# Six blocks merged into two in an eight-layer float32 network on one core

**Profile.** How to read it: one execution, slowest core, us unless ns; L and a number is a source line. 1 busy time by engine, 2 the same in 40 slices (tenths; PEclk the granted TensorE clock), 3 DMA queues, 4 the chain that set the end, 5 groups by cost and what they waited for, 6 DMA issues and landing times. The chain is left out here.

```text
span 2357.6 us, 30457 instructions
## 1 busy us (share of the span) xinstructions
PE 2278.5 (97%) x10960; PEld 1839.4 (78%) x10960; DVE 1178.1 (50%) x2058; ACT 989.7 (42%) x2598; POOL 852.1 (36%) x696
## 2 busy tenths in 40 slices
PE   7999999999999998999999998989999999998999
PEld 5888888888888876777977775667888888886887
DVE  6332323232332348996144445667666666666322
ACT  5534344343434336554365555544443334433000
POOL 3332232313232216774033321425544445443341
PEclk9999999999999999999999999999999999999999
DMA  4121111202021003221001001121101111001111
GB/s 155 34 62 37 40 45 32 59 19 72 19 63 37 23 5 113 72 63 41 14 28 28 24 5 70 53 65 41 46 23 35 34 45 46 23 19 42 49 51 38
DMA packets 54252, 104.05 MB, mean 44 GB/s; under 512 B 7392, under 2 KB 8928, under 8 KB 53984
## 3 DMA queue, kind: packets, MB, share of 16 engines
q1 hardware_dynamic: 51088, 91.20, 12.9%
q0 software_dynamic: 3024, 11.01, 1.5%
HBM read 100.09 MB, written 2.10 MB: 43 GB/s over the span
## 5 line engine op out<-in xcount | busy, mean ns | idle before, releaser
L64 PE MATMUL ps<-all_xn_hi,l_wq_hi 128*128 128x512 f32 x608 | 249.0, 410 | 2.9 <-POOL l_wq_lo L1529 2.7
L64 PE MATMUL ps<-l_wo_hi,l_heads_hi 128*128 128x512 f32 x608 | 248.1, 408 | 2.0 <-DVE l_heads_lo L2173 1.1
L68 PE MATMUL ps<-all_xn_lo,l_wq_hi 128*128 128x512 f32 x608 | 241.0, 396 | 0.0
L67 PE MATMUL ps<-all_xn_hi,l_wq_lo 128*128 128x512 f32 x608 | 240.3, 395 | 0.0
L67 PE MATMUL ps<-l_wo_hi,l_heads_lo 128*128 128x512 f32 x608 | 237.7, 391 | 0.0
L68 PE MATMUL ps<-l_wo_lo,l_heads_hi 128*128 128x512 f32 x608 | 237.4, 390 | 0.0
L774 POOL TENSOR_TENSOR all_h<-all_h,l_recip 128x512 f32<-128x512 f32 x64 | 66.6, 1040 | 323.4 <-DVE l_recip L1040 320.6
L1695 ACT ACTIVATE all_h<-all_h,l_neg_max 128x128 f32<-128x128 f32 x256 | 99.8, 393 | 179.1 <-DVE l_neg_max L1776 179.0
L1030 DVE TENSOR_TENSOR all_h<-ps,l_bias 128x512 f32<-128x512 f32 x64 | 44.2, 690 | 239.9 <-PE ps L841 173.0
L1543 POOL TENSOR_TENSOR l_q<-l_straight,l_crossed 128x512 f32<-128x512 f32 x64 | 83.1, 1298 | 160.0 <-DVE l_crossed L1733 159.3
L64 PEld LDWEIGHTS ps<-all_xn_hi,l_wq_hi 128*128 128x128 f32 x608 | 114.6, 189 | 31.5 <-POOL l_wq_lo L1529 5.6
(11 more groups left out here) (288 smaller groups left out, 5673.3 us busy)
## 6 DMA issues: line engine op xcount, KB each, us to landing
l_stage<-in_l_wq SPq DMA_DIRECT2D x76, 256.0 KB, 2.6
l_stage<-in_l_wo SPq DMA_DIRECT2D x76, 256.0 KB, 2.6
l_stage<-in_l_wv SPq DMA_DIRECT2D x43, 256.0 KB, 2.6
l_stage<-in_l_wk SPq DMA_DIRECT2D x43, 256.0 KB, 2.7
moe_stage<-in_experts SPq DMA_DIRECT2D x32, 256.0 KB, 2.6
glu_w<-in_glu_w POOLq DMA_DIRECT2D x14, 512.0 KB, 3.9
glu_scales<-in_glu_scale SPq DMA_DIRECT2D x7, 512.0 KB, 3.7
glu_stage<-in_glu_w POOLq DMA_DIRECT2D x7, 512.0 KB, 3.9
```

The source lines that it names most:

```text
L64: ins = nc.tensor.matmul(out, wh, xh, start=first, stop=False)
L67: nc.tensor.matmul(out, wl, xh, start=False, stop=False)
L68: return nc.tensor.matmul(out, wh, xl, start=False, stop=last)
```

**Old kernel.**

| | before |
|---|---|
| median time, 3 runs | 2358.34 us (2358.04 to 2360.87) |
| the profiled execution's own time | 2359.35 us |
| its span | 2357.6 us |
| PE busy | 2278.5 us (97%), 10960 matmuls |
| DVE busy | 1178.1 us (50%) |
| ACT busy | 989.7 us (42%) |
| POOL busy | 852.1 us (36%) |
| mean granted TensorE clock | 0.988 |
| bytes moved | 104.05 MB, mean 44 GB/s |

**Reference program.**

```python
x = x + L0_xattn(_layernorm(x), ctx, ...)    # 32 heads of 128, scores inside each batch
x = x + L0_ffn(_layernorm(x), ...)           # gated feed-forward, inner 1792, int4 weights with scales
x = x + L1_xattn(_layernorm(x), ctx, ...)    # 16 heads of 96, 4 of keys
x = x + L1_ffn(_layernorm(x), ...)           # linear with 16 low-rank updates
x = x + L2_xattn(_layernorm(x), ctx, ctx)    # linear attention
x = x + L2_ffn(_layernorm(x), ...)           # low-rank product
x = x + L3_xattn(_layernorm(x), ctx, ctx, mask, ...)   # 32 heads of 128, rotary, mask
x = x + L3_ffn(_layernorm(x), ...)           # 8 experts, the best 2 per token weighted
return x
```

**Patch.** The six blocks become two, called stretches: first attention, swiglu and narrow attention in the one; middle, last attention and experts in the other. The barrier and the clearing of semaphores are left at the end of each stretch alone, so four of the six ends of phases have neither. In their place:

- Loads into places that the phase before used wait for that phase's last projection (products_done). The tiles are laid out anew, so that what is loaded or made early overlaps only what is then unused.
- First attention and last attention turn tiles 0 to 3 for their follower (TurnedAhead, steps I0 to I3) among the last out products (steps O). Their followers, swiglu and experts, then turn only tiles 4 to 7.
- Swiglu starts with gate and up products B0 to B3 and turns tile 4 after them; its weights are loaded in halves, each with its own semaphore. Experts forms the router's logits of the first half before it turns tiles 4 to 7.
- Narrow attention and last attention turn tiles 0 to 3 into four banks, and prepare their first weights (steps Y) ahead of that.
- All eight tiles' statistics are counted on a semaphore, which the follower's second half of the norm waits for.

```diff
@@ -32,18 +32,25 @@
...
+class Stretch:
+
...
+
+    def __init__(self, nc, ctx):
+        self.nc, self.sems = nc, []
+        ctx.callback(self.clear)
+        self.block = ctx.enter_context(nc.Block())
+
+    def clear(self):
+        self.nc.clear_and_free_semaphores(self.sems)
+        self.nc.all_engine_barrier()
+
...
-
-    def __init__(self, nc, ctx, name):
-        self.nc, self.ctx, self.name, self.sems = nc, ctx, name, []
-        ctx.callback(self.clear)
-
-    def clear(self):
-        if self.sems:
-            self.nc.clear_and_free_semaphores(self.sems)
-            self.nc.all_engine_barrier()
+    def __init__(self, nc, ctx, name, stretch=None):
+        self.nc, self.ctx, self.name, self.stretch = nc, ctx, name, stretch
...
@@ -53,8 +60,8 @@
...
     def sem(self, name):
-        self.sems.append(self.nc.alloc_semaphore(f"{self.name}_{name}"))
-        return self.sems[-1]
+        self.stretch.sems.append(self.nc.alloc_semaphore(f"{self.name}_{name}"))
+        return self.stretch.sems[-1]
...
@@ -93,7 +100,8 @@
-    def __init__(self, t, G, half):
+    def __init__(self, t, G, half, after=None):
+        self.after = after
         self.nc, self.G, self.tiles = t.nc, G, range(half * HB, (half + 1) * HB)
...
@@ -103,6 +111,8 @@
...
         nc, G = self.nc, self.G
+        if self.after is not None:
+            v.wait_ge(self.after.stats_made, B)
         for tile in self.tiles:
...
@@ -145,50 +155,77 @@
...
+class TurnedAhead:
+
+
+    def __init__(self, t, G, ahead, banks):
+        self.nc, self.G, self.ahead, self.banks = t.nc, G, ahead, banks
+        self.turned, self.hi_done, self.lo_done = t.sem("ahead_turned"), t.sem("ahead_hi_done"), t.sem("ahead_lo_done")
+
+    def bank(self, n):
+        return self.G.ps[:, self.banks[n], :]
+
+    def cols(self, n):
+        return slice(n * P, (n + 1) * P)
+
+    def tensor(self, pe, n):
+        pe.wait_ge(self.ahead.h_made, n + 1)
+        for c in range(C):
+            col = slice(c * P, (c + 1) * P)
+            last = self.nc.tensor.transpose(self.bank(n)[:, col], self.G.h[:, n, col], self.G.ident[:])
+        last.then_inc(self.turned, 1)
+
+    def scalar(self, a, n):
+        a.wait_ge(self.turned, n + 1)
+        self.nc.scalar.copy(self.G.xn[0][:, :, self.cols(n)], self.bank(n).rearrange("p (c t) -> p c t", c=C)
+                            ).then_inc(self.hi_done, 1)
+
+    def vector(self, v, n):
+        v.wait_ge(self.hi_done, n + 1)
+        self.nc.vector.tensor_tensor(
+            self.G.xn[1][:, :, self.cols(n)], self.bank(n).rearrange("p (c t) -> p c t", c=C),
+            self.G.xn[0][:, :, self.cols(n)].bitcast(F32), ALU.subtract).then_inc(self.lo_done, 1)
+
...
         self.nc, self.G = t.nc, G
-        self.rest = Scales(t, G, 1)
+        self.before, self.rest = G.turned_ahead, Scales(t, G, 1, G.ahead)
         self.odd_made = t.sem("ln_odd_made")
...
         self.rest.vector_moments(v)
-        for tile in range(B):
+        self.rest.vector_scales(v)
+        for odd in (HB + 1, HB + 3):
+            v.wait_ge(self.before.turned, odd - HB + 1)
+            nc.vector.tensor_scalar(G.h[:, odd % HB, :], G.x[:, odd, :], G.mean_var[:, odd, 0:1],
+                                    G.rstd[:, odd:odd + 1], ALU.subtract, ALU.mult).then_inc(self.odd_made, 1)
+        for tile in range(HB, B):
             cols = slice(tile * P, (tile + 1) * P)
-            if tile == 1:
-                self.rest.vector_scales(v)
-            if tile in (2, 4):
-                odd = tile + 3
-                v.wait_ge(self.turned, odd - HB + 1)
-                nc.vector.tensor_scalar(G.h[:, odd % HB, :], G.x[:, odd, :], G.mean_var[:, odd, 0:1],
-                                        G.rstd[:, odd:odd + 1], ALU.subtract, ALU.mult).then_inc(self.odd_made, 1)
-            v.wait_ge(self.hi_done, tile + 1)
+            v.wait_ge(self.hi_done, tile - HB + 1)
             nc.vector.tensor_tensor(
...
         nc, G = self.nc, self.G
-        for tile in range(B):
-            if tile == 1:
-                self.rest.scalar_root(a)
-            if tile in (2, 3):
-                even = 2 * tile
-                a.wait_ge(self.turned, even - HB + 1)
-                self.rest.scalar_normed(a, even)
-            a.wait_ge(self.turned, tile + 1)
+        self.rest.scalar_root(a)
+        for even in (HB, HB + 2):
+            a.wait_ge(self.before.turned, even - HB + 1)
+            self.rest.scalar_normed(a, even)
+        for tile in range(HB, B):
+            a.wait_ge(self.turned, tile - HB + 1)
             cols = slice(tile * P, (tile + 1) * P)
...
     def tensor(self, pe):
-        for i in range(B):
-            if i >= HB:
-                pe.wait_ge(self.odd_made if i % 2 else self.rest.h_made, (i - HB) // 2 + 1)
+        for i in range(HB, B):
+            pe.wait_ge(self.odd_made if i % 2 else self.rest.h_made, (i - HB) // 2 + 1)
             for c in range(C):
...
@@ -200,7 +237,7 @@
 GLU_FIRST = (
-    "R0 X0 X1 X2 X3 B0 X4 B1 B2 B3 B4 X5 B5 B6 B7 B8 X6 B9 B10 B11 B12 B13 B14 X7 B15 S0 B16 B17 M0 B18 B19 B20 H0 "
+    "B0 R0 B1 B2 B3 X4 B4 X5 B5 B6 B7 B8 X6 B9 B10 B11 B12 B13 B14 X7 B15 S0 B16 B17 M0 B18 B19 B20 H0 "
     "B21 B22 S1 B23 M1 B24 B25 B26 S2 B27 H1 B28 B29 B30 B31 M2 H2 S3 D0 W0 D1 ")
...
@@ -225,30 +262,31 @@
...
     STEPS = [s for s in STEPS if s[1] != "W" or s[0] + 1 < NP]
-    assert STEPS.index((0, "R", 0)) < STEPS.index((0, "X", HB - 1))
+    assert STEPS.index((0, "R", 0)) < STEPS.index((0, "X", HB))
     assert all(STEPS.index((0, "X", x)) < STEPS.index((0, kind, n)) for x, kind, n in (
-        (HB - 1, "B", 0), (B - 1, "B", 2 * PER_UNIT), (B - 1, "D", 0)))
+        (B - 1, "B", 2 * PER_UNIT), (B - 1, "D", 0)))
     for kind in "XBSMHDW":
...
     with ExitStack() as ctx:
-        t = Tiles(nc, ctx, "glu")
+        t = Tiles(nc, ctx, "glu", G.stretch)
         w = t.sb("w", [P, W_RING, 2 * D], F32R)
...
         inner = t.pair("inner", [P, 2, I2, TOK])
-        w_in = [t.sem(f"w_in{i}") for i in range(W_RING)]
+        w_in = [[t.sem(f"{side}_in{i}") for side in ("gate", "up")] for i in range(W_RING)]
         scale_in, numbers_in, scales_in = t.sem("scale_in"), t.sem("numbers_in"), t.sem("scales_in")
...
         projected, added = t.sem("projected"), t.sem("added")
-        ahead, rest = Scales(t, G, 0), Scales(t, G, 1)
+        turned_ahead, ahead, rest = G.turned_ahead, Scales(t, G, 0), Scales(t, G, 1, G.ahead)
+        attention_products, G.ahead = G.products_done, ahead
         xn_turned, xn_hi, xn_out = t.sem("xn_turned"), t.sem("xn_hi"), t.sem("xn_out")
-        block = ctx.enter_context(nc.Block())
+        block = G.stretch.block
...
@@ -270,6 +308,7 @@
...
         def _(sp):
+            sp.wait_ge(*attention_products)
             sp.dma_start(gu_scale[:], d["glu_gu_scale"]).then_inc(scale_in, 16)
...
@@ -278,11 +317,13 @@
...
         def _(pool):
-            def load(i):
+            def load(i, side):
+                half = slice(side * D, side * D + D)
                 if i >= W_RING:
                     p, n = i // I2 - W_RING // I2, I2 + i % I2
-                    pool.wait_ge(multiplied, (p * UNITS + n + 1) * PER_UNIT)
-                pool.dma_start(w[:, i % W_RING, :], d["glu_w"][i // I2, i % I2]).then_inc(w_in[i % W_RING], 16)
+                    pool.wait_ge(multiplied, (p * UNITS + n) * PER_UNIT + side * C + C)
+                pool.dma_start(w[:, i % W_RING, half], d["glu_w"][i // I2, i % I2, :, half]
+                               ).then_inc(w_in[i % W_RING][side], 16)
...
@@ -303,9 +344,12 @@
...
+            pool.wait_ge(*attention_products)
             for i in range(W_RING):
-                load(i)
-            load_down(0)
+                load(i, 0)
+                load(i, 1)
+                if i == 1:
+                    load_down(0)
             split_down(0)
...
@@ -318,17 +362,16 @@
...
                     nc.gpsimd.tensor_tensor(a, a, b, ALU.add).then_inc(summed, 1)
-                    if side == 1 and hf == 1 and i + W_RING < I2 * NP:
-                        load(i + W_RING)
+                    if hf == 1 and i + W_RING < I2 * NP:
+                        load(i + W_RING, side)
...
                 if kind == "X":
-                    if n >= HB:
-                        pe.wait_ge(rest.h_made, n - HB + 1)
-                    if n >= OUTS:
-                        pe.wait_ge(xn_out, n - OUTS + 1)
+                    pe.wait_ge(rest.h_made, n - HB + 1)
+                    if n >= HB + OUTS:
+                        pe.wait_ge(xn_out, n - HB - OUTS + 1)
                     for c in range(C):
...
@@ -348,7 +391,7 @@
...
                     if p == 0 and n < OUTS:
-                        pe.wait_ge(xn_out, B)
+                        pe.wait_ge(xn_out, HB)
                     if n == 0:
...
@@ -365,11 +408,13 @@
...
                     rest.scalar_root(a)
+                    a.wait_ge(turned_ahead.turned, 1)
+                    rest.scalar_normed(a, HB)
```

(156 more changed lines are left out.)

22 lines of the change are left out of this document (9 added, 13 removed), and 2 rows, old and new, of the table LAST_FIRST_GROUP.

**After the run.** Faster: a run takes 0.78% less time than it did.

The changed kernel took 2341.33 us (median of 4 runs, 2340.33 to 2342.68) against 2359.61 us before (4 runs): a ratio of 0.9922, 95% interval [0.9908, 0.9936], so 18.3 us faster. The profiled spans are 2338.6 and 2357.6 us, 19.0 us apart.

The account below looks back on a forecast made before the run. TensorE was taken to bound the kernel, losing most around the change where phases meet. Gains of 7 + 7 + 6.5 + 5.5 = 26 us gave 2332 us, range 2324 to 2344.

Parts of the forecast that it names:

- That idle time and low clock at the phase changes are what can be had: Four windows around the removed barriers: 28.3 us idle, and 5.2, 3.5, 5.4 and 3.5 us of clock missing.
- Into narrow and last attention, 7 us each: Nothing should hinder key products there: 7 us each, most of the idle (5.7 and 5.9 us) plus some clock.
- Into swiglu, 6.5 us, with h of tile 4 as the limit: Entry into swiglu: 6.5 of 8.0 us idle gained, little clock; tile 4's h about 5.5 us after the last product.
- Into experts, 5.5 us: Entry into experts: 5.5 of 8.8 us idle gained, little clock; the chain to tile 4 leaves some 3 us idle.
- That turning ahead is worth its place: Among the last out products: turning tiles 0 to 3 there is only moved work, with no gain of its own given.
- The strongest way against it: At four phase ends, early splits or turns delay last out products, losing over 30 us: 2364 us; chance of slower 0.03.

**Why the prediction was right, and which of its terms were off.**

The kernel became 18.3 us faster, from 2359.61 to 2341.33 us. The prediction was 2332 us with a range of 2324 to 2344: the direction and the cause held, and the size was too large by 9 us. Its split of the gain did not hold: it took nearly all of it from idle time and little from the clock, where half came from each.

**The main cause.** The change is faster because four barriers between phases are gone. With the barriers alone put back, the new order and places kept, the kernel took 2365.75 us: 24.4 us more than the change, and 0.25% more than the kernel before. Two things hang on a barrier and lie partly over each other. The larger, by the runs, is that the next phase's loads can't be issued ahead of it: with nothing but those loads held back, the kernel took 2360.46 us, and TensorE waited 7.7 us for the first weights of swiglu and 3.9 to 4.9 us at the other three. The other is that TensorE and the weight splits stand until VectorE has added and counted the last tile: with only this meeting put back and the loads free it took 2353.39 us. Apart they cost 19.1 and 12.1 us, together 24.4. The gain comes half as idle time (79.1 us of the span without a matmul before, 69.6 after) and half as clock (PE busy 2278.5 to 2269.0 us for the same number of matmuls).

The Trainium skill says the same of loads, in "DMA: Bandwidth & Descriptors", section "Rules for kernel authors": issue a transfer early, compute, and wait for its semaphore late. The runs agree: 19.1 us between loads issued ahead of the phase change and loads issued at it.

**That idle time and low clock at the phase changes are what can be had.** Right. The windows around the four changes shrank from 200 us to 179.6 us, by 20.4 us, and nothing else moved by more than 0.9 us. But of the idle time there only 10.0 us went, where the forecast counted on 6.5 and 5.5 us at swiglu and experts and on most of 5.7 and 5.9 us at the two attentions, over 20 us in all. The other 10.2 us are busy time, through the clock, of which the forecast took only a part at the attentions and little elsewhere. That the total came into the range is partly luck: one part was reckoned too high and the other too low.

**Into narrow and last attention, 7 us each.** Last attention gave 5.9 us; only 2.1 of them are idle time, and 3.9 are busy time, as the clock is at 1.00 through its window now, where it was 0.91. Narrow attention gave 4.5 us, 1.6 of them idle time. The forecast said that nothing should stand in the way of the key products; the first of them waits 0.8 us for the low half of a weight, and the value products behind them 2.1 us:

```profile
1086.11 1.65 ACT L2150 CAST l_wk_hi<-l_stage 128x512 fp32r<-128x512 f32 x3
...
1088.13 3.28 SPq L1994 DMA_DIRECT2D l_stage<-in_l_wv  x3
...
1093.11 0.81 ACT L140 ACTIVATE all_h<-all_x,all_shift,all_rstd 128x512 f32<-128x512 f32 x1 [0.50 <-DVE all_shift L133]
1093.83 1.13 ACT L2150 CAST l_wv_hi<-l_stage 128x512 fp32r<-128x512 f32 x2
...
1094.51 1.30 POOL L2010 TENSOR_TENSOR l_wv_lo<-l_stage,l_wv_hi 128x512 fp32r<-128x512 f32 x1 [3.49 <-ACT l_wv_hi L2150]
...
1098.76 0.45 PE L71 MATMUL ps<-l_wv_hi,all_ctx_hi 128*128 128x384 f32 x1 [2.12 <-POOL l_wv_lo L2010]
```

Both are splits that stand late in ScalarE's list. The key weights landed by 1078.4 us, but ScalarE splits them from 1086.11 us, when it has normed tiles 0 to 3. The three places of the staging ring come free only then, so the value weights are asked for from 1088.13 us; each landed 2.6 us after its issue, the first at 1090.7. ScalarE begins to split them at 1093.83, behind the first key product's result and the norm of tile 4, which wait for TensorE and VectorE. GpSimd, which had waited 3.49 us for that, then forms three low halves one after the other, and they end as the value product begins. So the early loads helped here only as far as the engine that takes them up was free. This is read from the trace; no run changed the ring or the place of the splits.

**Into swiglu, 6.5 us, with h of tile 4 as the limit.** The wait for tile 4 is there, 1.8 us, but the chain ahead of it was reckoned too long: tile 4 is turned 3.7 us after the last product, where the forecast had its h at 5.5. The price was too low all the same: 8.7 us were gained. Of idle time 4.4 us went, less than the 6.5 of the forecast; some 4.2 us came from the clock, of which it took little. Where loads come late, the first swiglu product waits 7.7 to 8.2 us for its weights (measured with all else as in the change, or with the barriers back); with early loads TensorE does four products' work in that time and waits less, and the 13.7 us at the lower clock became 3.4 us.

**Into experts, 5.5 us.** This is the term that failed most: it gave 1.3 us. The time from the last out product to the first expert product did fall by 4.9 us, from 20.8 to 15.8 us. But 2.1 us of this are the 16 transposes of tiles 0 to 3, which were only moved, to a place ahead of it where PE is full. Another 1.5 us went back behind it. By idle time, in which the forecast reckoned, 8.8 us became 6.9, so 2.0 us went and not 5.5. The chain to tile 4 was read rightly (it is turned 5.2 us after the last product, and PE waits 2.5 us for it behind the first logits), but the 3.3 us of idle time that the forecast left hold little more than this wait. Behind it PE waits 1.4 us for the split of tiles 4 to 7 and 0.8 and 0.4 us around the turned logits, and these the forecast didn't count. And the clock took 0.7 us instead of giving some: it was at its lower level for 6.8 us from the turning of tile 4 on and for 3.4 us more at the first expert products, 10.2 us against 6.8 before. With ten spare matmuls in the pause of 2.5 us the clock stayed at 1.00 and the whole place became 3.6 us shorter in the one trace taken; that kernel took 2338.35 us, 3.0 us less, with one of its four runs at 2344.73. The Trainium skill has this in "TensorE: Matmul & The Clock Gate", section "Why this matters for your kernels": it advises against long idle gaps of TensorE between bursts of matmuls, since the lower clock comes back after them. The filled pause agrees in kind; the pause here, 2.5 us, is shorter than the gaps that the Trainium skill warns of there, and the measurement counts.

**That turning ahead is worth its place.** The forecast said that the turning is only moved and gave no price to it, and the runs show hardly any: with tiles 0 to 3 turned after the last out product the kernel took 2342.02 us against 2341.33, less apart than runs of one kernel are. TensorE is full under the out products, so work moved there is not hidden (the stretch ahead of experts grew by 2.1 us). It fills a pause at the start of the next phase: at swiglu 1.3 us by the trace; at experts the wait for tile 4 was long enough to hold it anyway.

**What no term had.** 1.1 us are lost at the two clearings that are left: one instruction now clears the semaphores of three phases and takes 0.75 and 0.80 us, where it took 0.22 and 0.18 us at these two places before, and TensorE's wait at the middle phase grew from 2.4 to 3.1 us. Inside narrow attention 0.9 us are lost in small steps of 0.13 us, in all six kernels with the new layout alike; the cause stays open.

**The strongest way against it**, that early splits and turns stand in front of the last out products, did not come about: the stretch up to the last out product of each phase kept its length, but for the transposes put into it.

**What to carry to other kernels.**

At a phase change of a kernel that one engine bounds, ask first when the next weights are asked for, then which engine has to come to the meeting last; measure the two apart and together and don't add them up: here late loads alone cost 19.1 us, the meeting alone 12.1, and both 24.4. Work moved under a stretch where the bounding engine is full is paid in full. When a wait is shortened, look at what stands to either side of it: busy time can change as much as idle time, through the clock. In one trace here, matmuls that compute nothing were cheaper than the pause of 2.5 us that they filled.

**What the runs showed that was not expected.**

- Barriers put back cost 24.4 us, the late loads alone 19.1 and the meeting alone 12.1: 6.8 us of overlap. With the meeting removed and the loads still late, 78% of the cost is left; with the loads early and the meeting kept, half.
- Half of the gain at the four places is busy time of TensorE (10.2 of 20.2 us), for the same matmuls, as the time at the lower clock fell from 37.5 to 13.6 us.
- Ten more 128x512 matmuls (2.43 us of TensorE) made the place they stand in 3.6 us shorter in the one trace taken.
- Clearing the semaphores of three phases at once takes longer than those of one: 0.75 and 0.80 us, against 0.18 to 0.37 us at the six clearings before.
